# Three opening loads of the gate weights issued by ScalarE instead of SyncE

## The edit

The three transfers of `wc` are issued from ScalarE's program, ahead of its first cast. SyncE issues the four head chunks one after another and then the rest in the order that it had. Sizes, destinations and semaphores of all transfers stay as they were, and so do all orders of work on the engines.

```diff
@@ SyncE's program
-            def load_wc(n, chunks):
-                sp.dma_start(wc_raw[:, chunks, :],
-                             w_gate_t[:, DC + chunks.start:DC + chunks.stop, :]).then_inc(ld_wc[n], 16)
...
-            load_head(0)
-            load_wc(0, slice(0, 1))
-            load_head(1)
-            load_head(2)
-            load_wc(1, slice(1, 2))
-            load_head(3)
-            load_wc(2, slice(2, DC))
+            for c in range(DC):
+                load_head(c)
             load_mt(0)
@@ ScalarE's program
+            def load_wc(n, chunks):
+                act.dma_start(wc_raw[:, chunks, :],
+                              w_gate_t[:, DC + chunks.start:DC + chunks.stop, :]).then_inc(ld_wc[n], 16)
+
...
+            load_wc(0, slice(0, 1))
+            load_wc(1, slice(1, 2))
+            load_wc(2, slice(2, DC))
             split_head(0)
             split_wc(0)
```

## The program it belongs to

```python
memory_proj = einsum('bme,de->bmd', memory, W_mem)
scores = einsum('bnd,bmd->bnm', x, memory_proj) / sqrt(512)
attn = softmax(scores)
memory_context = einsum('bnm,bmd->bnd', attn, memory_proj)
gate_input = concatenate([x, memory_context], axis=-1)
gate = sigmoid(einsum('bnf,df->bnd', gate_input, W_gate) + b_gate)
fused = x + gate * memory_context
out = fused * rsqrt(mean(fused ** 2) + 1e-6) * norm_w
```

## The kernel as it stood

| | before |
|---|---|
| device time, median of 3 runs (lowest to highest) | 257.48 us (256.69 to 257.69) |
| time of the profiled execution, and its span | 256.74 us, 254.9 us |
| TensorE (PE) busy, share of the span | 248.4 us, 97% |
| VectorE (DVE) busy | 197.4 us, 77% |
| ScalarE (ACT) busy | 119.1 us, 47% |
| chain of work that ended last: TensorE's share | 95% |
| bytes moved by DMA | 41.07 MB |
| DMA queue issued from SyncE, median of one head chunk from issue to landing | 5.0 us |

### One profiled run, no edit

The page is one execution under the profiler, slowest core; times in us unless marked ns, Lnnn a source line. Parts: engine busy times, 40 slices in busy tenths (PEclk is TensorE's granted clock), DMA queues, the critical chain, the costliest instruction groups (busy, mean ns, idle before and its releaser), DMA issues.

```text
span 254.9 us, 3908 instructions
## 1 busy us (share of the span) xinstructions
PE 248.4 (97%) x1234; PEld 208.2 (82%) x1234; DVE 197.4 (77%) x382; ACT 119.1 (47%) x295; POOL 25.2 (10%) x71
## 2 busy tenths in 40 slices
PE   8999999999999999999999999999999999999990
PEld 4888888878888888888888888888888888888890
DVE  3879988886789848897679858898488876577485
ACT  3687544542635344562445435353545524352332
POOL 1000001210111101110011101111012100111121
PEclk9999999999999999999999999999999999999997
DMA  6999912427443192524734283532424251311022
GB/s 217 412 399 386 418 64 95 156 82 255 200 148 139 44 359 75 188 82 145 269 101 152 78 298 154 165 123 81 166 81 166 86 189 58 123 44 58 24 82 82
DMA packets 15997, 41.07 MB, mean 161 GB/s; under 512 B 1776, under 2 KB 5616, under 8 KB 14064
## 3 DMA queue, kind: packets, MB, share of 16 engines
q1 hardware_dynamic: 15840, 40.77, 43.3%
q10 hardware_dynamic: 144, 0.13, 0.1%
HBM read 30.67 MB, written 10.22 MB: 160 GB/s over the span
## 4 chain that ended last, share of the span: by engine, by line
PE 95%; issue 2%; DVE 1%; ACT 0%; POOL 0%; POOLq 0%; DVEq 0%
PE ps_gate L826 7%; PE ps_gate L827 7%; PE ps_gate L825 7%; PE ps_gate L821 7%; PE ps_gate L819 7%; PE ps_gate L820 7%; PE ps L819 7%; PE ps L821 7%; PE ps L820 7%; PE ps L885 6%; PE ps L907 6%; PE ps_ctx L825 2%; PE ps_ctx L827 2%; PE ps_ctx L826 2%; PE ps_ctx L820 2%; PE ps_ctx L819 2%
## 5 line engine op out<-in xcount | busy, mean ns | idle before, releaser
L353 ACT ACTIVATE row<-row 128x512 f32<-128x512 f32 x31 | 19.6, 633 | 23.7 <-DVE row L600 18.7
L346 ACT ACTIVATE squares<-row 128x512 bf16<-128x512 f32 x31 | 19.6, 633 | 18.4 <-DVE row L636 18.4
L274 POOL TENSOR_TENSOR safe_sq<-mean_sq,eps 128x1 f32<-128x1 f32 x31 | 5.9, 190 | 220.0 <-ACT squares L346 220.0
L600 DVE TENSOR_TENSOR row<-ps_gate,e_sum 128x512 f32<-128x512 f32 x14 | 9.7, 691 | 22.6 <-PE ps_gate L821 22.6
L819 PE MATMUL ps_gate<-wx_hi,xt_hi 128*128 128x512 f32 (+1 forms) x68 | 26.8, 395 | 0.0
L821 PE MATMUL ps_gate<-wx_hi,xt_lo 128*128 128x512 f32 (+1 forms) x68 | 26.2, 385 | 0.0
L820 PE MATMUL ps_gate<-wx_lo,xt_hi 128*128 128x512 f32 (+1 forms) x68 | 26.0, 383 | 0.0
L644 DVE SCALAR_TENSOR_TENSOR result<-row,inv_rms,gain 128x512 f32<-128x512 f32 x31 | 23.1, 744 | 0.6 <-POOL inv_rms L277 0.6
L340 ACT COPY ps_ctx<-ps_gate 128x512 f32<-128x512 f32 x14 | 8.0, 570 | 33.1 <-PE ps_gate L827 33.1
L636 DVE SCALAR_TENSOR_TENSOR row<-row,x_rows 128x512 f32<-128x512 f32 x31 | 21.4, 690 | 1.0
L819 PE MATMUL ps<-xt_hi,w_hi 128*128 128x512 f32 x56 | 22.1, 394 | 0.0
(11 more groups left out here) (158 smaller groups left out, 577.3 us busy)
## 6 DMA issues: line engine op xcount, KB each, us to landing
x_rows<-x_dram SPq DMA_DIRECT2D x8, 1024.0 KB, 5.3
out_dram<-result SPq DMA_DIRECT2D x31, 256.0 KB, 2.0
xt_raw<-x_t_dram SPq DMA_DIRECT2D x7, 1024.0 KB, 8.6
mt<-mem_t_dram SPq DMA_DIRECT2D x8, 512.0 KB, 3.4
m<-mem_dram SPq DMA_DIRECT2D x8, 512.0 KB, 3.3
blocks_dram<-spare SPq DMA_DIRECT2D x7, 256.0 KB, 2.0
spare<-blocks_dram SPq DMA_DIRECT2D x28, 64.0 KB, 2.0
x_rows<-head_dram SPq DMA_DIRECT2D x4, 384.0 KB, 5.0
```

What stands on the lines that cost most here:

```text
L346: act.activation(squares[:, b % 2], row[:, at], ACT.Square, scale=SCALE, accum_out=mean_sq[:, b:b + 1]).then_inc(sq_done, 1)
L353: act.activation(row[:, at], row[:, at], ACT.Tanh, scale=0.5).then_inc(tanh_done, 1)
```

## On the chip

The kernel now needs 0.52% more time.

| | before | after |
|---|---|---|
| device time, median of 9 runs (lowest to highest) | 256.99 us (256.56 to 257.69) | 258.71 us (257.26 to 259.27) |
| ratio after to before, 95% interval | | 1.0052 (1.0038 to 1.0065) |
| time of the profiled execution, and its span | 256.74 us, 254.9 us | 258.71 us, 256.9 us |
| TensorE (PE) busy | 248.4 us, 97% | 249.4 us, 97% |
| DMA issued by SyncE (q1) and ScalarE (q10) | 40.77 and 0.13 MB | 39.72 and 1.18 MB |

The change makes the kernel slower by 0.52%, which is 1.3 us (257.0 x 0.0052). The ratio is taken over all runs; the medians alone are 1.7 us apart, as the median after lies in the upper of two clusters. The nine times after are not spread evenly. Three lie at 257.26 to 257.56 us and six at 258.60 to 259.27 us, with nothing between. The profiled execution is one of the six.

What follows compares the result with a forecast made beforehand. The prediction took TensorE, fed almost without a gap once the first weights land, to bound the kernel. The first chunk's chain (+0.65 to +0.85 us) and roughly the same shift at the third chunk gave +0.9 us: 258.4 us, range 257.2 to 259.8.

Steps and rivals of the forecast that it cites:

- An earlier issue buys no bandwidth; it only changes who shares it.: Second to fourth head transfers, issued 0.4 to 1.4 us sooner: engines already full, 311 GB/s between 3 and 4 us.
- The first chunk moves by 0.84 us: First head chunk, used at 3.79 us: some 256 KB of gate weights move beside it, 0.84 us at 311 GB/s.
- the fold behind it by 0.65 to 0.85 us: Chain from the first chunk's landing to the fold at 6.40 us moves with it, less at most 0.2 us.
- The third head chunk is cast at about 8.9 us.: 512 KB more ahead of it, 1.3 us; TensorE would start it at about 10.0 us instead of 9.14.
- A delay in its first real work goes to the end nearly whole.: TensorE, fed almost without a gap once the first weights land, does not absorb a delay in its first real work later.
- The clock stood among the other ways for the time to end: TensorE's idle stretch after the warm-up keeps its slow clock longer: adds 0.6 to 1 us, time 259.2 us.
- an even share by bytes: The DMA queues share evenly by bytes instead of taking turns row by row: adds 0.6 to 1 us, time 259.2 us.
- the table load ahead of the issues: ScalarE's table load of 1.28 us stands ahead of its transfer issues: adds 0.6 to 1 us, time 259.2 us.

## Looking back

### Why the prediction was right in direction and range, and what it mis-sized

The forecast was a loss of 0.9 us, 258.4 us, with 257.2 to 259.8 us as the range. It was counted from 257.48 us, the median of three runs; over nine runs the kernel before has a median of 256.99 us. Measured were a ratio of 1.0052 (1.0038 to 1.0065), a loss of 1.3 us, and a median of 258.71 us. The highest chance, 0.52, stood on a change within half a per cent and 0.40 on a larger loss; the measured ratio lies just past that border, and its interval reaches to both sides. The main cause of the measured outcome is that the first weights arrive 0.96 us later, and that TensorE, which then stands idle between its warm-up and its first real matmul, stays at its slow level for some 3 us longer (seen in the one profiled execution; six of the nine runs lie near its time). Two more dummy matmuls over that hole, with the transfers left as the change has them, brought the ratio from 1.0052 (1.0038 to 1.0065) down to 1.0016 (1.0007 to 1.0024). So 0.9 us of the loss goes with the hole, which the trace explains by the clock, and 0.4 us is what the late data cost once it is filled.

- **"An earlier issue buys no bandwidth; it only changes who shares it."** Right. From 3 to 4 us the transfer engines were full before and after (311 and 354 GB/s). By 4.0 us 0.19 MB of gate weights had moved beside 0.38 MB of SyncE's queue, and the total was not above the one before (0.58 against 0.64 MB).
- **The first chunk moves by 0.84 us, the time of 0.26 MB at 311 GB/s, and the fold behind it by 0.65 to 0.85 us.** The mechanism is right for the chunk, and the size was a little small: it was used at 4.75 us instead of 3.79, +0.96 us. An estimate puts 0.76 us of it to the 0.23 MB more that had been moved when the chunk was used (at the 302 GB/s of that stretch), and 0.2 us to a slower start of the transfers (178 GB/s between 2 and 3 us where it was 301), which the sum did not have. The fold moved by 1.20 us, from 6.40 to 7.60 us. Its last operand `wc_lo` came only 0.63 us later (made from 6.13 us on instead of 5.50) and was not what it waited for: TensorE was still busy with slow matmuls. That the first gate transfer is the one that does this was shown by moving it alone (ratio 1.0052 again) and by putting it ahead of the first chunk in one queue (1.0071).
- **The third head chunk is cast at about 8.9 us.** It was cast at 8.93 us. But TensorE took it up at 11.00 us and not at 10.0, because its earlier matmuls had started late and gone slowly. In this execution the later sharing did not bind. With the hole filled TensorE was fast enough to reach that chunk: it took it up at 9.94 us, and its first two matmuls took 0.70 us instead of 0.45.
- **"A delay in its first real work goes to the end nearly whole."** This step failed for the late data alone. With the hole filled, the first real matmul was as late (5.33 us against 4.36 before), and the kernel lost only 0.4 us by the ratio. In the traces the reason is what the first real matmuls then cost: they start later but at the fast level, six of them in 1.68 us, where the kernel before spends 2.43 us on them, most of it at the slow one. The dummies take over the slow stretch. The trace with the hole filled shows less of this at its first scores, which come 0.73 us later than before; its execution was somewhat above its kernel's median (257.67 against 257.52 us), and the one before somewhat below (256.74 against 256.99 us).
- **The clock stood among the other ways for the time to end, and not in the sum.** This is the term that was missed. The prediction named the idle stretch as a thing that could keep the slow clock longer, for 0.6 to 1 us, and gave 259.2 us for it. In the profiled execution nine matmuls took 0.88 us more than before, and six of the nine runs lie at 258.6 to 259.3 us. By the times it was the common case and not the exception. The sum of 0.9 us was therefore near the measured loss partly by luck, with the wrong two parts: it gave the data 0.9 us where 0.4 was measured, and the clock nothing where it was 0.9. No run lies between 257.6 and 258.6 us, around the forecast time; the forecast sits between two clusters.
- **The two other dangers named, an even share by bytes and the table load ahead of the issues, did not come.** ScalarE's issues started at 0.75 us and the table load followed them, from 2.16 to 3.44 us, while ScalarE then still waited 1.30 us for the first chunk. Between 3 and 4 us the two queues moved packets in equal number (73 and 74) and not in equal bytes (0.20 and 0.15 MB).

That no transfer has to be moved for it was shown in the kernel before, with a shorter warm-up and so a hole: six warm-up matmuls instead of eight gave 1.0032 (1.0020 to 1.0043), and four gave 1.0031, with matmuls 0.43 us apart until 9.1 us in its trace. Whether the hole counts or the smaller amount of work ahead of it was not separated. That a hole does not do it every time was seen too. With the first gate transfer alone on ScalarE's queue, a profiled execution of 257.26 us had a hole of 1.3 us, but its last warm-up matmul was already fast, and so were its first real ones. The nine times after fit this (three at 257.3 to 257.6 us), yet only one of the upper cluster was profiled for the changed kernel itself, so for its three lower runs the early rise is argued from its neighbour and not shown, and so is the late rise for the other five of its upper cluster.

The Trainium skill, in TensorE: Matmul & The Clock Gate, section "What's actually happening", says that the slow level is the default, that activity releases it, and that the chip's observation runs freely and does not start anew with the kernel. The traces agree on the first: every kernel began with matmuls 0.43 us apart and reached 0.23 us later. What TensorE did is not all that decides: behind a hole the first real matmuls were fast in three profiled executions, and in two others the rise came at about 9.1 us. What decides between them in one and the same kernel was not measured here; by the Trainium skill it would be how the kernel's start falls against that free-running observation.

### What to carry to other kernels

Let a warm-up of TensorE reach the first real matmul; when a change makes the first data later, lengthen the warm-up with it. Here the clock cost more than the data (0.9 and 0.4 us). In this opening what counts is what moves beside the first chunk that an engine waits for: a second queue added no bandwidth where the transfer engines were full, and it took away the precedence that one queue's order gave. When a kernel's times fall in two clusters, a median, or one profiled execution, describes one of them; read the durations of the first matmuls to see which.

### What the runs showed that was not expected

- The time when TensorE's fast level came differed by 5 us between executions of almost the same opening: by about 4.1 us with the first gate transfer alone moved (an execution of 257.26 us), against about 9.1 us with the whole change (258.71 us).
- A hole of 1.5 us in the kernel before cost no more than one of 0.9 us (1.0031 and 1.0032).
- Data that arrive 0.96 us later cost only 0.4 us when the dummy matmuls go on until they arrive.
- The granted clock in the windows read 1.00 in stretches where the matmuls took 0.43 us each. Only their durations told the level.
- Between 2 and 3 us the transfer engines moved 178 GB/s with the change and 301 before, although two queues had work for them instead of one.
